# Moving the q and k loads of the attention stage from SyncE's queue to ScalarE's, and the output stores with them

### What does this kernel compute?

```python
xn = _layernorm(x, axis=-1)
# _L0_attn_ref
q = jnp.einsum('bse,edh->bsdh', x, Wq) + bq
k = jnp.einsum('bse,edh->bsdh', x, Wk) + bk
v = jnp.einsum('bse,edh->bsdh', x, Wv) + bv
...
scores = jnp.einsum('bsdh,bseh->bsde', q, k) / np.float32(np.sqrt(D))
attn = jax.nn.softmax(scores, axis=-1)
out = jnp.einsum('bsde,bseh->bsdh', attn, v)
...
x = x + _L0_attn_ref(xn, ...) + _L0_ffn_ref(xn, ...)
```

### What was edited?

The q and k loads of the attention stage are issued by ScalarE: the first two pairs ahead of its loop, the pair for chunk cki + 2 behind the eighth exponential of chunk cki. SyncE keeps its stores alone, in tile order, each waiting only for VectorE's mark of its quarter. GpSimd's code is as it was.

```diff
-                sy.wait_ge(BO[0].h, 8 * 16)
-                sy.wait_ge(BO[1].h, 8 * 16)
-                qk_load(sy, 0)
-                qk_load(sy, 1)
-                for cki in range(4 * NT):
-                    if cki + 2 < 4 * NT:
-                        sy.wait_ge(TEN.h, ten_schunk(cki))
-                        qk_load(sy, cki + 2)
-                    if cki % 4 == 3 and cki // 4 >= 2:
-                        tt = cki // 4 - 2
-                        emit_out(tt, 0)
-                        emit_out(tt, 2)
-                for tt in (NT - 2, NT - 1):
+                for tt in range(NT):
                     emit_out(tt, 0)
                     emit_out(tt, 2)
 
@@ -815,6 +803,12 @@
 
             @block.scalar
             def _(s):
+                s.wait_ge(BO[0].h, 8 * 16)
+                s.wait_ge(BO[1].h, 8 * 16)
+                if taps:
+                    s.wait_ge(SQ.h, tap_xnT_sq)
+                qk_load(s, 0)
+                qk_load(s, 1)
                 for tt in range(NT):
                     for ck in range(4):
                         cki = tt * 4 + ck
@@ -826,6 +820,8 @@
                             s.activation(ebf[cki % 3][:, g * 512:(g + 1) * 512],
                                          s_ps[gidx % 3][:], AF.Exp).then_inc(SCA.h, 1)
                             SCA.n += 1
+                        if cki + 2 < 4 * NT:
+                            qk_load(s, cki + 2)
```

### What did one profiled run look like?

The page is one execution under the profiler, slowest core; times in us unless marked ns, Lnnn a source line. Parts: engine busy times, 40 slices in busy tenths (PEclk is TensorE's granted clock), DMA queues, the critical chain, the costliest instruction groups (busy, mean ns, idle before and its releaser), DMA issues.

```text
span 1642.2 us, 20272 instructions; the slowest of 8 cores (1622.9 to 1642.2 us)
## 1 busy us (share of the span) xinstructions
PE 1379.8 (84%) x8705; PEld 692.8 (42%) x8705; DVE 216.4 (13%) x268; ACT 484.9 (30%) x504; POOL 212.5 (13%) x127
## 2 busy tenths in 40 slices
PE   2479999999999999999599999999999679433451
PEld 1234444444444444444344444444444457333341
DVE  4742000000000000000000000000000245432233
ACT  5821011001100233333423333323333446222331
POOL 1011111111111111111001111101111120112122
PEclk9999999999999999999599999999999655555555
DMA  9709888787778877777557766777777664767699
GB/s 247 215 7 90 77 77 77 77 77 77 77 77 77 77 77 77 77 77 77 103 52 77 76 66 68 73 77 77 77 69 86 92 95 61 101 96 103 100 116 142
DMA packets 440871, 144.77 MB, mean 88 GB/s; under 512 B 433408, under 2 KB 433440, under 8 KB 439584
## 3 DMA queue, kind: packets, MB, share of 16 engines
q0 software_dynamic: 340160, 109.92, 63.6%
q1 hardware_dynamic: 100480, 32.51, 10.8%
q10 hardware_dynamic: 144, 1.05, 0.2%
HBM read 207.20 MB, written 20.97 MB: 139 GB/s over the span
## 4 chain that ended last, share of the span: by engine, by line
PE 74%; DMA 12%; issue 6%; ACT 4%; DVE 2%; POOL 1%; SPq 0%; POOLq 0%; ACTq 0%; DVEq 0%
PE qk_ps L427 40%; PE f_ps L611 27%; PE s_ps L787 3%; DMA kst<-qkscr 3%; DMA xasm<-x_in 2%; DMA out<-xasm 2%; DMA xasm_e<-x_in 1%; ACT sqd L255 1%; DMA out<-xasm_e 1%; DMA qkscr<-tsb 1%; ACT xnT L242 1%; PE a_ps L804 1%; PE f_ps L616 1%; PE tr_ps L284 1%; DMA wsl<-wall 1%
## 5 line engine op out<-in xcount | busy, mean ns | idle before, releaser
L427 PE MATMUL qk_ps<-xnT,wsl 128*128 128x512 bf16 x3072 | 665.8, 380 | 2.9 <-DMA wsl<-wall 1.9
L427 PEld LDWEIGHTS qk_ps<-xnT,wsl 128*128 128x128 bf16 x3072 | 300.9, 98 | 367.1 <-issue 6.6
L611 PE MATMUL f_ps<-xnT,wsl 128*128 128x512 bf16 x2048 | 450.2, 381 | 1.1 <-ACT tsb L551 1.1
L611 PEld LDWEIGHTS f_ps<-xnT,wsl 128*128 128x128 bf16 x2048 | 198.4, 98 | 250.6 <-issue 18.1
L643 ACT ACTIVATE ffno<-f_ps,fb_sb 128x512 f16<-128x512 f32 x64 | 152.4, 2629 | 299.0 <-PE f_ps L616 299.0
L826 ACT ACTIVATE ebf<-s_ps 128x512 bf16<-128x512 f32 x256 | 129.2, 619 | 199.7 <-PE s_ps L787 199.5
L838 DVE RECIPROCAL rdb<-b_ps 128x16 f32<-128x16 f32 x64 | 16.0, 250 | 1170.7 <-PE b_ps L807 1170.3
L380 POOL DMA_DIRECT2D wsl<-wall x46 | 77.2, 1677 | 652.9 <-PE qk_ps L427 640.6
L804 PE MATMUL a_ps<-vall,ebf 128*128 128x32 bf16 x1024 | 60.3, 188 | 120.5 <-DVE tmpa_full L843 119.1
L787 PE MATMUL s_ps<-qst,kst 8*128 8x128 bf16 x1024 | 127.8, 299 | 37.4 <-DMA kst<-qkscr 31.5
L466 ACT ACTIVATE qsks<-qk_ps,bqss 128x512 bf16<-128x512 f32 x16 | 36.8, 2535 | 369.0 <-PE qk_ps L427 369.0
(11 more groups left out here) (67 smaller groups left out, 379.2 us busy)
## 6 DMA issues: line engine op xcount, KB each, us to landing
wsl<-wall POOLq DMA_DIRECT2D x80, 1024.0 KB, 11.6
xt<-x_in SPq DMA_DIRECT2D x7, 2048.0 KB, 16.4
xasm<-x_in POOLq DMA_DIRECT2D x10, 1024.0 KB, 14.1
xasm_e<-x_in POOLq DMA_DIRECT2D x6, 1024.0 KB, 12.3
out<-xasm POOLq DMA_DIRECT2D x10, 512.0 KB, 11.7
out<-xasm SPq DMA_DIRECT2D x10, 512.0 KB, 9.9
qkscr<-tsb SPq DMA_DIRECT2D x16, 256.0 KB, 2.6
out<-xasm_e POOLq DMA_DIRECT2D x6, 512.0 KB, 11.6
```

The lines of the kernel that those rows point to most:

```text
L427: mm = t.matmul(qk_ps[bank + half][:], wsl[ft % 2][:, c * P:(c + 1) * P], xnT[:, c * TPC + half * 512: c * TPC + (half + 1) * 512], start= ...
L611: t.matmul(f_ps[bank + half][:], wsl[ft % 2][:, c * P:(c + 1) * P], xnT[:, c * TPC + half * 512: c * TPC + (half + 1) * 512], start=(c == ...
```

### What were the times without the change?

| what | us |
|---|---|
| time, median of 3 | 1632.7 (1631.54 to 1636.41) |
| the profiled execution, its own time | 1643.74 |
| its span, slowest core (core 7) | 1642.2 |
| attention stage, 1292 to 1642: PE busy | 184.79 of 350 |
| the same: DMA share, granted TensorE clock | 0.72, 0.50 |
| 1475 to 1525 (50 us): DMA share | 0.70 |

### Did it help?

Change in run time: -3.9%.

Over all comparisons the kernel after took 1574.1 us in the median, the kernel before 1635.6; the ratio is 0.9614, with a 95% interval of 0.959 to 0.9638. (One execution in ten of the kernel before and two in ten of the kernel after, up to 1812 us, were disturbed and are left out of the ratio.) The profiled execution of the kernel after took 1566.38 us, with a span of 1564.8 us on core 5, against a span of 1642.2 us before.

What follows compares the result with a forecast made beforehand. The prediction took late release of the residual buffer, behind SyncE's delayed stores, to bound the attention stage. 33 us at the first recycled load plus 38 in four rounds, less 10 for overlap, gave 1632.7 - 71 + 10 = 1572 us, range 1552 to 1598.

Steps and rivals of the forecast that it cites:

- TensorE was held by VectorE, and VectorE by the residual load: Last attention stage: TensorE idled 119.1 us because VectorE had not emptied its PSUM banks; VectorE itself waited for the residual tile.
- The stores stand behind the scores of the tile two ahead: SyncE issues two of a tile's four stores only after the scores two tiles ahead, delaying the residual load reusing their buffer.
- The first recycled load: First residual load into a reused buffer, waiting for earlier stores: forecast to start at 1355.5 instead of 1388.62, 33 us earlier.
- A round of a tile: Time per tile between residual loads: 48.2 us before, 38.7 forecast from GpSimd's sequence; four rounds give 38 us.
- The overlap: SyncE's stores now overlap GpSimd's transfers instead of filling its pauses: 2 us taken back for each of five rounds, 10 in all.
- The sum: Forecast total: 1632.7 us, less up to 71 off the end, plus 10 taken back, gives 1572 us.
- Issuing the q and k loads from ScalarE: Attention q and k loads, issued at the same point of the order by ScalarE, which has idle time: about zero.
- The other side: Store traffic slows GpSimd transfers and q and k loads, so rounds take 50 us again, ending near 1642 us; slower 0.03.

### Why was the prediction right?

**The main cause of the measured gain is that the two stores of a residual buffer leave as soon as their data is ready, so that the buffer can be loaded again earlier.** With SyncE's stores issued early, and the q and k loads left in SyncE's queue, the kernel took 1574.6 us; the full change took 1574.1. With the q and k loads on ScalarE but the stores held back, it took 1639.8 us, where the kernel before took 1634.4 on the same occasion. That last kernel holds the stores of tile 5 until 1605.1 us, though its last k load was issued at 1570.7, right behind which the kernel before stores them, which costs it up to 15 us by an estimate from the ends of the traces (29.4 us of stores behind VectorE's last operation in place of 14.4). So with the stores late the second queue may be worth 10 to 15 us, and the early stores alone are worth about 60.

- *TensorE was held by VectorE, and VectorE by the residual load.* This was said and it holds. TensorE's wait for an emptied PSUM bank was 119.1 us before, 24.8 after, and 111.8 with the stores held back. VectorE's wait for the residual loads fell from 150.9 to 55.2 us.
- *The stores stand behind the scores of the tile two ahead.* They do, up to tile 4, and in fact behind two pairs of q and k loads of the tile three ahead as well. The forecast read the release from the trace, so this changes none of its numbers.
- *The first recycled load starts at 1355.5 in place of 1388.6 us.* It started at 1352.3. About 2 of the 3 us of difference were there before the stage's first such wait: GpSimd's last store ahead of it was issued at 1341.2 in place of 1343.2.
- *A round of a tile falls from 48.2 us to 38.7 by GpSimd's order alone, and to about 40.7 with the traffic that overlaps it.* It measured 37.6 on the slowest core, overlap included. The term that was too long is the landing of GpSimd's last store and the step to the next load. It was put at 11.6 us, the median of all such stores, plus 0.7, and it measured 10.8, 9.7, 10.2 and 9.8 us in the four rounds. The step from the second half load to the last store was put at 11.8 us and measured 12.9 in the mean, and the one from half to half was right (14.6).
- *The overlap costs 10 us, 2 in each of four rounds and 2 behind the last load.* Its size was about right. With SyncE's stores left out altogether a round took 35.9 us, 1.7 less than with them, and behind the last load it was 62.1 us after against 60.7 before.
- *The sum, 71 us off and 10 back.* The medians moved by 61.5 us, from 1635.6 to 1574.1, and the forecast of 1572 us is 2 us off. Part of that closeness is luck. The two profiled executions stand 77.4 us apart (36.3 at the first recycled load, 42.5 in the rounds, 1.4 lost behind the last), as the one of the kernel before lay 8 us above its median and the one of the kernel after 8 us below. Over the eight cores of the two executions the mean is 72.8 us. So the terms came out larger than forecast in these traces, the median did not, and where in a median execution the 11 to 16 us lie is not shown.
- *Issuing the q and k loads from ScalarE is worth about zero.* Beside early stores this holds on the slowest core: 1574.6 us with one queue against 1574.1 with two (the mean core is some 5 us shorter with two). The wait for k was 31.5 us before and 37.0 after. With the stores held back it fell to 11.7 us, and there the second queue may be worth the 10 to 15 us named above. The Trainium skill, page DMA: Bandwidth & Descriptors, section "Issuing engines are not separate DMA queues", says that transfers started by different engines run on the same 16 DMA engines and interleave, so that only issue time is saved. The two kernels with early stores agree, at 1574.6 and 1574.1 us.
- *The other side*, that the added overlap brings a round back to 50 us, did not come: the DMA share rose from 0.72 to 0.89 over the stage, and GpSimd's stores took 11.1 and 12.5 us to land in the median of their two groups, where they had taken 11.7 and 11.6.

What now paces the stage is GpSimd's own order of two loads and two stores. With its stores moved to SyncE the kernel took 1555.3 us and a round 32.7; there the DMA engines are full.

### What carries over to other kernels?

When a buffer is recycled, look at what stands ahead of its release in the issuing engine's program order, not only at what the release depends on: here two stores whose data had long been ready waited behind q and k loads for the tiles two and three later, and that set the pace. The sign of it was a busy share of 0.72 on the DMA engines while the compute engines were idle; the same transfers took 350 us in one order and 279 in the other. Moving loads to another engine's queue was not needed for it: an earlier place in the old queue gave the same time. And an experiment that puts an old order back should be compared with it store by store, down to the last tile: here two stores held longer than before hid up to 15 us.

### What did the runs show of the hardware?

The same stores go out as very different packets by the engine that issues them. Part 3 of the page (queue, kind: packets, MB, share of 16 engines) of the kernel after:

```profile
q0 software_dynamic: 340160, 109.92, 66.4%
q1 hardware_dynamic: 83584, 28.31, 8.6%
```

And of the kernel in which SyncE issues GpSimd's stores too:

```profile
q0 software_dynamic: 337856, 101.53, 62.4%
q1 hardware_dynamic: 149376, 36.70, 13.4%
```

The counts by size, of the kernel after and of the other:

```profile
DMA packets 440870, 144.77 MB, mean 93 GB/s; under 512 B 433408, under 2 KB 433440, under 8 KB 439584
```

```profile
DMA packets 504358, 144.77 MB, mean 94 GB/s; under 512 B 498944, under 2 KB 498976, under 8 KB 503072
```

8.39 MB, 16 stores, moved from GpSimd's queue to SyncE's. GpSimd's lost 2,304 packets and SyncE's gained 65,792. Of the packets of 2 to 8 KB there are 2,048 fewer, which at 8.39 MB makes 4,096 bytes each: one partition's 1024 floats, 128 packets a store. Of those under 512 bytes there are 65,536 more, 128 bytes each, which is the run of 32 floats in the access pattern. The remaining 256, 16 a store, are small in either queue. The packets' time hardly differs: GpSimd's queue lost 0.664 x 1564.8 - 0.624 x 1548.1 = 73 us of the 16 engines, SyncE's gained 0.134 x 1548.1 - 0.086 x 1564.8 = 73 us. The same traffic differs by up to 10 us between two kernels' traces (SyncE's queue with the same packets: 0.086 x 1564.8 = 135 us in the kernel after, 0.076 x 1640.1 = 125 us with the stores late), so the equality holds to about that. So here the number of packets did not price the transfer.

GpSimd issues two loads, or two stores whose data are ready, far apart. In the four rounds of the kernel after the second half load starts 13.3 to 16.0 us after the first, and the second store 9.1 to 10.7 us after the first, though the instructions are shown as 2.76 and 1.69 us long. What fills the time between them no view shows. One distance of each kind makes up about 25 of the 37.6 us of a round.
